# A two-layer attention and mixture-of-experts kernel: the shared expert's silu as one ScalarE function

## The chip, the cores and the metric

The kernel runs on one core of a Trainium2 chip. The metric is the device time of one execution in microseconds (us). A core has TensorE (PE, matmuls; its weight loads are listed as PEld), VectorE (DVE), ScalarE (ACT), GpSimd (POOL) and SyncE (SP, which issues most DMAs). They run side by side, each works off its own instructions in order, and they wait for one another on semaphores.

## The reference, cut to what matters

Two layers, each a cross attention and a feed-forward part with 16 routed experts and one shared expert, over x of (32, 256, 256):

```python
x = x + _L0_xattn_ref(_layernorm(x), ctx_1024, ctx_1024, ...)
x = x + _L0_ffn_ref(_layernorm(x), ...)
x = x + _L1_xattn_ref(_layernorm(x), ctx_1024, mask_BxS2_ik0, ...)
x = x + _L1_ffn_ref(_layernorm(x), ...)
# the part that the change touches, in layer 0 and in layer 1:
shared = jax.nn.silu(xf @ Ws_g.T) * (xf @ Ws_u.T) @ Ws_d.T
shared = jax.nn.silu(xf @ Sg) * (xf @ Su) @ Sd
```

The routed experts come from a sigmoid with groups (layer 0, four of 16) or from a softmax (layer 1, two of 16). Everything is float32.

## The kernel before, in words

Each layer has two phases. The **attention phase** goes over the 32 sequences (256 tokens each): attention, the shared expert, the choice of experts, and the scatter of the normalised rows into a table in memory, sorted by expert. The **expert phase** then runs over tiles of 128 sorted rows (272 in layer 0, 144 in layer 1) and stores the routed results, which layer 1's attention phase and a last loop gather again.

In the attention phase the sequences are worked off in halves: sequence 2u + s has the half (u, s), and s also picks one of two sets of buffers (`X[s]`, `W[s]`, PSUM banks 4s to 4s + 3). A half of the program does a piece of several sequences at once. The table `ORDER` writes out by hand, for each engine and layer, the stages of one half and whose they are: `a` is this half's sequence, `b` the one before, `c` the one before that, `n` the next, `d` and `m` further ones. `run_halves` calls the stages in this order. For ScalarE:

```python
"ACT0": "exp1:b KB:a V:a Q:a xn2:c OT:b xnT2:c aff:c xn1:n th:c OnT:b TH:c MTs:a exp0:a xnT1:n",
"ACT1": "Q:a OT:b xn2:c xnT2:c MTs:a th:c exp0:a TH:c exp1:a xn1:n V:n xnT1:n KB:n",
```

Stages that the prediction speaks of, by line:

- `MTs` (L737): ScalarE copies the transposed row maxima out of PSUM; TensorE's `ST0` (L1312, L1315), the transposed scores of the first eight heads, waits for it.
- `exp0`, `exp1` (L746): ScalarE's exponentials of the scores of eight heads each, two instructions of 120x1024. `exp0` waits for `ST0`; `ST1` waits for `exp0` (it reuses the PSUM banks); `exp1` waits for `ST1`.
- `xn1` (L791): ScalarE normalises the next sequence; it waits for VectorE's `shift1` (L897), which waits for GpSimd's `rstd1` (L621). TensorE's `T1` (L1233) transposes the result, ScalarE's `xnT1` (L701) copies that, and TensorE's `Q` (L1266) projects it. Then come `PV` (L1324) and the scores `S0` (L1290), whose maxima VectorE takes (L918); from them come `MT` (L1299) and the next `MTs`.
- `TH` (L776): ScalarE takes tanh of half the shared expert's gate product in PSUM (128x512). `HS` on VectorE then makes silu and the product in two instructions: (tanh + 1) times the gate product into `HG` (L986), and 0.5 times `HG` times the up product, from PSUM, into `HU` (L989). TensorE's `SH` (L1383) multiplies `HU` with the down weights.
- In layer 0, `OnT` (L758) is ScalarE's copy ahead of `TH`; TensorE's `Wo` (L1349) needs it, and VectorE's `x1` (L954), behind `HS` on VectorE, waits for `Wo`.
- TensorE's `rank` (L1394) waits for VectorE's mask of chosen experts (L1083); it stands in layer 1 between `T1` and `Q`.
- In the expert phase ScalarE uses its silu function directly (L823).

ScalarE can evaluate only functions whose table is loaded; the compiler puts `ACT_TABLE_LOAD` instructions where the next function needs another table.

Of the kernel before, what the change touches and what calls it, by code (L numbers as in the profile page):

```python
# [15 lines left out]
ALU = mybir.AluOpType  # L16
ACT = mybir.ActivationFunctionType
# [53 lines left out]
    "OnT": (1, 0), "Wo": (1, 0), "xb": (1, 1), "x1": (1, 0), "lg": (1, 1), "GU": (2, 2),  # L71
    "nm": (0, 1), "th": (1, 1), "TH": (1, 1), "HS": (1, 1), "SH": (1, 1), "base": (1, 1), "aff": (1, 0),
    "st": (16, 16), "mask": (1, 1), "rank": (1, 1), "slots": (1, 1), "sc": (128, 64),
    "c_ln": (3, 8), "c_at": (5, 5), "c_ff": (1, 2), "c_rt": (26, 13),
}


# [81 lines left out]
def build(nc, a, out):  # L159
    ctx = ExitStack()  # L160

    def sb(name, shape, dt=F32):
        return ctx.enter_context(nc.sbuf_tensor(name, shape, dt))

    def sem(name):
        return ctx.enter_context(nc.semaphore(name))

    with ctx:
        ps = ctx.enter_context(nc.psum_tensor("ps", [P, 8, 512], F32))
# [47 lines left out]
        W = [sb(f"W{s}", [P, H, LQ]) for s in range(2)]  # L217
# [5 lines left out]

        OTb = [W[s][:, 0:4, :] for s in range(2)]
        TH = [W[s][:, 4:6, :] for s in range(2)]
        HG = [W[s][:, 6:8, :] for s in range(2)]
        HU = [W[s][:, 8:10, :] for s in range(2)]
        OnT = [W[s][:, 10:12, :] for s in range(2)]
        xT2 = [W[s][:, 12:14, :] for s in range(2)]
# [32 lines left out]
        sig = {(n, s): sem(f"{n}{s}") for n in PER for s in range(2)}  # L262
# [25 lines left out]
        def at(n, L, u, k=None):  # L288

            per = PER[n][L]  # L290
            return (NIT * PER[n][0] if L else 0) + per * u + (per if k is None else k)
# [386 lines left out]
        def _(e):  # L678
# [14 lines left out]
            def attention_phase(L):  # L693
# [80 lines left out]
                def gates(u, s):  # L774
                    e.wait_ge(sig["GU", s], at("GU", L, u, 1))
                    e.activation(TH[1 - s], ps[:, 4 * (1 - s) + 2, :].rearrange(  # L776
                        "p (c q) -> p c q", c=2), ACT.Tanh, scale=0.5).then_inc(sig["TH", s], 1)

                def values(u, s):
                    e.wait_ge(sig["KV_ps", s], at("KV_ps", L, u))  # L780
# [14 lines left out]
                def with_normalised(u, s):  # L795
# [3 lines left out]
                    for t in range(QT):  # L799
# [4 lines left out]
                stages = {"aff": with_normalised, "xn1": lambda u, s: normalise(u, s, 1), "xn2": lambda u, s: normalise(u, s, 2),  # L804
                          "OT": outputs_T, "xnT1": copy_xT1, "KB": keys, "V": values,
                          "xnT2": copy_xT2, "th": logits, "TH": gates,
                          "Q": queries, "MTs": maxima_T,
                          "exp0": lambda u, s: exps(u, s, 0), "exp1": lambda u, s: exps(u, s, 1)}
# [32 lines left out]
        def _(e):  # L841
            count = {}

            def link(ins, c, s, L, u):

                k = count[c, s] = count.get((c, s), 0) + 1
                ins.then_inc(sig[c, s], 1)
                e.wait_ge(sig[c, s], at(c, L, u, k))
# [33 lines left out]
            def attention_phase(L):  # L882
# [96 lines left out]
                def hidden(u, s):  # L979

                    if L == 0:
                        count["c_ff", s] = 0
                    e.wait_ge(sig["TH", s], at("TH", L, u))
                    g_ps = ps[:, 4 * (1 - s) + 2, :].rearrange("p (c q) -> p c q", c=2)
                    u_ps = ps[:, 4 * (1 - s) + 3, :].rearrange("p (c q) -> p c q", c=2)
                    link(e.scalar_tensor_tensor(out=HG[1 - s], in0=TH[1 - s], scalar=1.0,  # L986
                                                in1=g_ps, op0=ALU.add, op1=ALU.mult), "c_ff", s, L, u)
                    e.wait_ge(sig["GU", s], at("GU", L, u))
                    e.scalar_tensor_tensor(out=HU[1 - s], in0=HG[1 - s], scalar=0.5,  # L989
                                           in1=u_ps, op0=ALU.mult, op1=ALU.mult  # L990
                                           ).then_inc(sig["HS", s], 1)
                    assert count["c_ff", s] == PER["c_ff"][L], count

                def base(u, s):
# [13 lines left out]
                def place(u, s):  # L1008
                    place_rows(L, u, s)
                    assert count["c_rt", s] == PER["c_rt"][L], count  # L1010

                stages = {
                    "out": outputs, "x1": x1, "shift2": shift2, "HS": hidden,
                    "ln1": ln1, "choose": choose, "weigh": lambda u, s: weigh_experts(L, u, s),
                    "shift1": shift1, "base": base, "place": place,
# [527 lines left out]
```

## Time and profile before

| what | value |
|---|---|
| median of 3 runs | 2563.11 us (2562.43 to 2563.28) |
| the profiled execution, its own time | 2561.38 us |
| its span, first to last instruction | 2559.4 us |
| mean granted TensorE clock | 0.93 of full speed |
| PE busy | 2052.9 us, 80% of the span |
| PEld busy | 1596.9 us, 62% |
| DVE busy | 1602.3 us, 63% |
| ACT busy | 1068.9 us, 42% |
| POOL busy | 1010.0 us, 39% |

The shares are averages over four phases with different limits. Layer 0's attention phase lies between about 35 and 750 us, its expert phase follows up to about 1280 us, layer 1's attention phase ends about 2083 us, and its expert phase and the last gathering fill the rest. What bounds a phase is read from its own rounds: which wait ends last there.

### The profile page before, as it was taken

Reading aid. Unit: us, or ns where it says so; the run is one execution under the profiler, and the core shown is the slowest. Engines: PE = TensorE matmul, PEld = TensorE weight load, DVE = VectorE, ACT = ScalarE, POOL = GpSimd, SP = SyncE. Lnnn points to the kernel's source line nnn. Section 1 sums busy time; section 2 is a strip of 40 time slices with the busy share of each in tenths; the row PEclk is TensorE's granted clock in tenths of the full one; section 3 lists DMA queues with packets and bytes.
Section 4 is the critical chain, followed back from the end, with each engine's and each line's share of the span. In section 5 each row is a group of like instructions: output and inputs, shape, how many; then the busy total and the mean of one; then the engine's idle time right before and its main releaser. Section 6 shows DMA issues by size and latency. Waiting matters only on the chain.

```text
span 2559.4 us, 53315 instructions
## 1 busy us (share of the span) xinstructions
PE 2052.9 (80%) x16352; PEld 1596.9 (62%) x16353; DVE 1602.3 (63%) x5293; ACT 1068.9 (42%) x2212; POOL 1010.0 (39%) x1115
## 2 busy tenths in 40 slices
PE   5999999999956999999848888888888849998000
PEld 3777777777735778787636666666666637876000
DVE  3788888888862444444436878888888734444333
ACT  3555555555522333333325554555555513333000
POOL 1344444444445000000054666666666333000666
PEclk9999999999977999999969999999999979999555
DMA  5122222222235444444452333323333144444555
GB/s 204 55 80 80 80 80 75 78 77 78 72 90 149 148 149 148 148 150 150 138 175 68 93 98 96 95 94 100 96 95 97 61 83 148 148 149 137 170 179 167
DMA packets 206441, 292.76 MB, mean 114 GB/s; under 512 B 34229, under 2 KB 155319, under 8 KB 205879
## 3 DMA queue, kind: packets, MB, share of 16 engines
q1 hardware_dynamic: 164199, 185.12, 23.0%
q0 software_dynamic: 37584, 102.81, 12.9%
q10 hardware_dynamic: 4608, 4.20, 1.1%
q8 instruction: 28, 0.46, 0.1%
q14 instruction: 22, 0.18, 0.0%
HBM read 155.69 MB, written 136.33 MB: 114 GB/s over the span
## 4 chain that ended last, share of the span: by engine, by line
PE 53%; POOL 16%; issue 15%; DVE 9%; DMA 4%; ACT 2%; SPq 1%; POOLq 0%; DVEq 0%; ACTq 0%
PE ps L1438 15%; POOL ygath L612 9%; PE ps L1446 7%; POOL xsort L556 4%; PE ps L1374 4%; PE ps L1451 4%; PE ps L1290 3%; PE ps L1312 3%; PE ps L1324 2%; PE ps L1266 2%; PE ps L1349 2%; PE ps L1383 2%; PE ps L1457 2%; DVE mx L918 2%; DMA ygath<-ysort,yidx 1%
## 5 line engine op out<-in xcount | busy, mean ns | idle before, releaser
L1438 PE MATMUL ps<-wgu,ygath 128*128 x1664 | 440.8, 388 | 28.0 <-issue 23.3
L556 POOL DMA_INDIRECT xsort<-xn,xidx x384 | 380.1, 990 | 161.8 <-issue 114.2
L612 POOL DMA_INDIRECT ygath<-ysort,yidx x384 | 376.9, 981 | 152.4 <-issue 99.9
L1178 DVE TENSOR_TENSOR ygath<-ygath,ps 128x128 f32<-128x128 f32 x416 | 119.8, 288 | 441.4 <-ACT ygath L823 441.4
L918 DVE TENSOR_REDUCE mx<-ps 128x16 f32<-128x1920 f32 x128 | 276.0, 2156 | 130.4 <-PE ps L1290 130.3
L1438 PEld LDWEIGHTS ps<-wgu,ygath 128*128 128x128 f32 x1664 | 285.0, 191 | 74.4 <-issue 52.4
L604 POOL CAST yidx<-rows_of 128x8 uint32 (+1 forms) x64 | 12.4, 194 | 682.3 <-SPq L295 680.1
L621 POOL TENSOR_TENSOR rstd<-ve,cst 128x2 f32<-128x2 f32 x128 | 91.8, 717 | 446.3 <-DVE ve L892 444.9
L827 ACT ACTIVATE ygath<-ps 128x256 f32<-128x256 f32 x416 | 159.8, 384 | 230.9 <-PE ps L1451 230.7
L1374 PE MATMUL ps<-W,wsgu 128*128 128x256 f32 x1024 | 253.9, 392 | 0.0
L1446 PE MATMUL ps<-wd,ygath 128*128 x832 | 248.1, 380 | 2.8 <-DVE ygath L1190 2.8
L823 ACT ACTIVATE ygath<-ps 128x128 f32<-128x128 f32 x416 | 115.5, 278 | 301.4 <-PE ps L1438 301.2
L1451 PE MATMUL ps<-cst,ygath 128*128 128x128 f32 x832 | 160.6, 275 | 64.6 <-DMA ygath<-xsort 64.5
L1312 PE MATMUL ps<-Q,KB 32*120 32x256 f32 x2048 | 165.0, 409 | 51.5 <-ACT mxT L737 30.3
L1374 PEld LDWEIGHTS ps<-W,wsgu 128*128 128x128 f32 x1024 | 187.7, 193 | 29.6 <-issue 8.5
L1451 PEld LDWEIGHTS ps<-cst,ygath 128*128 128x128 f32 x832 | 117.5, 142 | 108.0 <-DMA ygath<-xsort 66.3
L1186 DVE COPY ygath<-ps 128x256 f32<-128x256 f32 x416 | 174.6, 420 | 3.5 <-PE ps L1446 3.5
L1446 PEld LDWEIGHTS ps<-wd,ygath 128*128 128x128 f32 x832 | 146.9, 189 | 36.6 <-issue 4.7
L746 ACT ACTIVATE W<-ps,maskT 120x1024 f32<-120x1024 f32 x128 | 135.7, 1111 | 76.6 <-PE ps L1315 76.6
L746 ACT ACTIVATE W<-ps 120x1024 f32<-120x1024 f32 x128 | 124.1, 1021 | 85.0 <-PE ps L1315 83.6
L1312 PEld LDWEIGHTS ps<-Q,KB 32*120 32x120 f32 x2048 | 79.8, 182 | 96.1 <-ACT W L746 45.1
L1290 PE MATMUL ps<-KB,Q 32*128 32x240 f32 x2048 | 134.3, 378 | 6.0 <-DVE mx L918 3.6
(174 smaller groups left out, 3831.1 us busy)
## 6 DMA issues: line engine op xcount, KB each, us to landing
ygath<-xsort SPq DMA_DIRECT2D x416, 128.0 KB, 2.1
ysort<-ygath SPq DMA_DIRECT2D x208, 256.0 KB, 2.3
based<-XO SPq DMA_DIRECT2D x64, 256.0 KB, 2.0
XB<-in_x SPq DMA_DIRECT2D x32, 256.0 KB
wgu<-in_wgu SPq DMA_DIRECT2D x2, 4096.0 KB, 13.9
XB<-based SPq DMA_DIRECT2D x32, 256.0 KB
X<-based SPq DMA_DIRECT2D x32, 256.0 KB
out_x<-X SPq DMA_DIRECT2D x32, 256.0 KB, 2.3
```

The costliest lines, as they stand in the source:

```text
L556: e.indirect_dma_start(out=xsort, in_=xn2[s][:, t, :], in_offset=None, out_offset=bass.IndirectOffsetOnAxis(ap=xidx[s][:, t * 4 + k:t * 4 ...
L612: e.indirect_dma_start(out=ygath[s][:, t * 4 + k, :], out_offset=None, in_=ysort, in_offset=bass.IndirectOffsetOnAxis(ap=yidx[s][:, t * 4 ...
L746: ins = e.activation(W[s][0:LK, HC * r + 2 * j:HC * r + 2 * j + 4, :], ps[0:LK, 4 * s + j:4 * s + j + 2, :].rearrange("p j (h q) -> p (j h ...
L827: e.activation(xtT[r % 2], ps[:, r % 2, 0:D].rearrange("p (c q) -> p c q", c=DC), ACT.Copy).then_inc(eT[h], 1)
L918: e.tensor_reduce(mx[:, r].rearrange("p j t h -> p j (t h)"), ps[:, 4 * s:4 * s + 4, 0:4 * LK].rearrange("p j (x k) -> p j x k", k=LK), AX ...
L1186: e.tensor_copy(yt[q], ps[:, 6 + h, 0:D]).then_inc(eY[h], 1)
L1290: mm = e.matmul(ps[:, 4 * s + j, t * 2 * LK:(t + 1) * 2 * LK], Q[s][rows, r, t * P:(t + 1) * P], KB[s][rows, r].rearrange("p h k -> p (h k)"),
L1312: e.matmul(ps[0:LK, 4 * s + j, h * LQ:(h + 1) * LQ], KB[s][rows, r, h, :], Q[s][rows, r, :], start=True, stop=False)
L1374: mm = e.matmul(ps[:, 4 * (1 - s) + 2 + half, m % 2 * LQ:(m % 2 + 1) * LQ], wsgu[:, c, m * P:(m + 1) * P], xT2[1 - s][:, c, :], start=(c = ...
L1438: mm = e.matmul(ps[:, 2 + h, 0:2 * F], xtT[h][:, c, :], wgu[:, bass.ds(x * (DC * 2 * F) + c * 2 * F, 2 * F)], start=(c == 0), stop=(c == D ...
L1446: e.matmul(ps[:, 6 + h, 0:D], hT[h], wd[:, bass.ds(x * D, D)], start=True, stop=True).then_inc(eD[h], 1)
L1451: mm = e.transpose(ps[:, r % 2, c * P:(c + 1) * P], xt[r][:, c * P:(c + 1) * P], ident)
```

## The change

`TH` computes silu instead of tanh, so that its result is the finished factor; `HS` on VectorE becomes one product of that factor and the up product in PSUM. The buffer `HG` and the semaphore step between the two old instructions go. `HS` now waits for `TH` and for the second half of the gate and up products before its only instruction.

```diff
-    "c_ln": (3, 8), "c_at": (5, 5), "c_ff": (1, 2), "c_rt": (26, 13),
+    "c_ln": (3, 8), "c_at": (5, 5), "c_ff": (0, 1), "c_rt": (26, 13),
...
-        HG = [W[s][:, 6:8, :] for s in range(2)]
...
                 def gates(u, s):
                     e.wait_ge(sig["GU", s], at("GU", L, u, 1))
                     e.activation(TH[1 - s], ps[:, 4 * (1 - s) + 2, :].rearrange(
-                        "p (c q) -> p c q", c=2), ACT.Tanh, scale=0.5).then_inc(sig["TH", s], 1)
+                        "p (c q) -> p c q", c=2), ACT.Silu).then_inc(sig["TH", s], 1)
...
                     e.wait_ge(sig["TH", s], at("TH", L, u))
-                    g_ps = ps[:, 4 * (1 - s) + 2, :].rearrange("p (c q) -> p c q", c=2)
+                    e.wait_ge(sig["GU", s], at("GU", L, u))
                     u_ps = ps[:, 4 * (1 - s) + 3, :].rearrange("p (c q) -> p c q", c=2)
-                    link(e.scalar_tensor_tensor(out=HG[1 - s], in0=TH[1 - s], scalar=1.0,
-                                                in1=g_ps, op0=ALU.add, op1=ALU.mult), "c_ff", s, L, u)
-                    e.wait_ge(sig["GU", s], at("GU", L, u))
-                    e.scalar_tensor_tensor(out=HU[1 - s], in0=HG[1 - s], scalar=0.5,
-                                           in1=u_ps, op0=ALU.mult, op1=ALU.mult
-                                           ).then_inc(sig["HS", s], 1)
+                    e.tensor_tensor(HU[1 - s], TH[1 - s], u_ps, ALU.mult).then_inc(sig["HS", s], 1)
```

The compiler's table loads follow from it. ScalarE's instructions of layer 1's loop, second half, before (W is the tile of exponentials and, in other columns, of `TH`'s result; the bracket names the semaphore):

```order
L746 ISA [waits ST0]
L746 ACTIVATE W<-ps,maskT 120x1024 x2
L776 ACTIVATE W<-ps 128x512 [waits GU0]
L741 REGISTER_ALU
L746 ACTIVATE W<-ps,maskT 120x1024 [waits ST0]
L746 ACTIVATE W<-ps,maskT 120x1024
L791 ACTIVATE xn<-XL,nmr,rstd 128x256 [waits c_ln1]
```

The same place with the change (all lines from here on are one lower):

```order
L745 ISA [waits ST0]
L745 ACTIVATE W<-ps,maskT 120x1024 x2
L775 ACT_TABLE_LOAD
L775 ACTIVATE W<-ps 128x512 [waits GU0]
L740 REGISTER_ALU
L745 ACT_TABLE_LOAD [waits ST0]
L745 ACTIVATE W<-ps,maskT 120x1024 x2
L790 ACTIVATE xn<-XL,nmr,rstd 128x256 [waits c_ln1]
```

In layer 1 both loads stand between the exponentials of `exp0` and those of `exp1`, the second behind the wait for `ST1`.

ScalarE's instructions of layer 0's loop, second half, with the change (before, the two loads are not there):

```order
L757 ACTIVATE W<-ps 128x512 [waits OnT_ps1]
L775 ACT_TABLE_LOAD
L775 ACTIVATE W<-ps 128x512 [waits GU0]
L736 ACTIVATE mxT<-ps 128x256 [waits MT0]
L740 ISA
L745 ACT_TABLE_LOAD
L745 ACTIVATE W<-ps 120x1024 [waits ST0]
```

In layer 0 neither load carries a wait: one stands behind `OnT` and ahead of `TH`, the other behind `MTs` and ahead of `exp0`.

## Rows read from the trace of the kernel before

**Rows 1.** Stretches with regular rounds, layer 1 and layer 0: busy us (instructions).
```profile
core 0: us, PE busy (x) PEld busy (x) DVE busy (x) ACT busy (x) POOL busy (x), PEclk, DMA share, GB/s
1366.43:2037.01 670.58, 578.00 (x5655) 422.22 (x5655) 544.46 (x1624) 353.70 (x639) 415.31 (x446) 1.00 0.30 93
35.48:707.55 672.07, 649.08 (x6115) 505.35 (x6115) 545.09 (x1888) 380.52 (x643) 303.15 (x320) 0.99 0.23 77
```
**Rows 2.** Timeline of ScalarE, layer 1, a late round: start, duration, line, work, [idle before <-releaser].
```profile
1715.79 2.12 ACT L746 ACTIVATE W<-ps,maskT 120x1024 f32<-120x1024 f32 x2 [1.27 <-PE ps L1315]
1717.80 0.60 ACT L776 ACTIVATE W<-ps 128x512 f32<-128x512 f32 x1
1719.43 2.12 ACT L746 ACTIVATE W<-ps,maskT 120x1024 f32<-120x1024 f32 x2 [1.03 <-PE ps L1315]
1721.83 1.09 ACT L791 ACTIVATE xn<-XL,nmr,rstd 128x256 f32<-128x256 f32 x2 [0.28 <-DVE nmr L897]
```
**Rows 3.** ScalarE by line, layer 1's regular rounds: busy us, mean ns | idle before, releaser.
```profile
L791 ACT ACTIVATE xn<-XL,nmr,rstd 128x256 f32<-128x256 f32 x58 | 31.6, 592 | 7.8 <-DVE nmr L897 7.8
L776 ACT ACTIVATE W<-ps 128x512 f32<-128x512 f32 x29 | 17.3, 597 | 0.0
```
**Rows 4.** TensorE by line, the same stretch.
```profile
L1266 PE MATMUL ps<-xnT,wq 128*128 128x256 f32 x232 | 57.3, 390 | 1.2 <-ACT xnT L701 1.2
...
L1394 PE MATMUL ps<-m,mat 128*128 128x16 bf16 x29 | 5.3, 182 | 32.9 <-DVE m L1083 32.9
```
**Rows 5.** Timeline of ScalarE, layer 1, an early round.
```profile
1366.43 0.38 ACT L737 ACTIVATE mxT<-ps 128x256 bf16<-128x256 f32 x1 [4.76 <-PE ps L1299]
...
1368.33 2.12 ACT L746 ACTIVATE W<-ps,maskT 120x1024 f32<-120x1024 f32 x2 [1.18 <-PE ps L1315]
...
1373.97 1.08 ACT L791 ACTIVATE xn<-XL,nmr,rstd 128x256 f32<-128x256 f32 x2
...
1388.71 0.38 ACT L737 ACTIVATE mxT<-ps 128x256 bf16<-128x256 f32 x1 [4.79 <-PE ps L1299]
```
**Rows 6.** Timeline of TensorE in the same early round.
```profile
1376.65 1.99 PE L1266 MATMUL ps<-xnT,wq 128*128 128x256 f32 x8 [0.58 <-ACT xnT L701]
```
**Rows 7.** Timeline of ScalarE, layer 0, one round.
```profile
317.42 1.94 ACT L746 ACTIVATE W<-ps 120x1024 f32<-120x1024 f32 x2 [1.45 <-PE ps L1315]
...
333.74 0.60 ACT L758 ACTIVATE W<-ps 128x512 f32<-128x512 f32 x1 [1.44 <-PE ps L1341]
334.23 0.59 ACT L776 ACTIVATE W<-ps 128x512 f32<-128x512 f32 x1
...
337.31 0.38 ACT L737 ACTIVATE mxT<-ps 128x256 bf16<-128x256 f32 x1 [2.48 <-PE ps L1299]
```
**Rows 8.** Timeline of VectorE in the same round of layer 0.
```profile
335.84 0.68 DVE L986 SCALAR_TENSOR_TENSOR W<-W,ps 128x512 f32<-128x512 f32 x1
...
336.56 0.69 DVE L989 SCALAR_TENSOR_TENSOR W<-W,ps 128x512 f32<-128x512 f32 x1
...
337.20 0.69 DVE L954 TENSOR_TENSOR X<-ps,XL 128x512 f32<-128x512 f32 x1
```
**Rows 9.** Timeline of TensorE in the same round of layer 0.
```profile
335.27 1.89 PE L1349 MATMUL ps<-wo,W 128*128 128x256 f32 x8
```
**Rows 10.** ScalarE by line, whole run: the table loads of the expert phases.
```profile
L823 ACT ACT_TABLE_LOAD x2 | 2.6, 1283 | 0.0
```
**Rows 11.** Timeline of ScalarE round one of these loads.
```profile
790.13 0.38 ACT L827 ACTIVATE ygath<-ps 128x256 f32<-128x256 f32 x1 [1.28 <-PE ps L1451]
790.53 1.28 ACT L823 ACT_TABLE_LOAD   x1
791.84 0.28 ACT L823 ACTIVATE ygath<-ps 128x128 f32<-128x128 f32 x1
```
**Rows 12.** Timeline of VectorE in layer 1's late round.
```profile
1719.97 0.69 DVE L989 SCALAR_TENSOR_TENSOR W<-W,ps 128x512 f32<-128x512 f32 x1
...
1721.63 0.16 DVE L897 SCALAR_TENSOR_TENSOR nmr<-mv,rstd 128x2 f32<-128x2 f32 x1 [0.98 <-POOL rstd L621]
```

## The prediction

> **What bounds the kernel now.** I read the span by stretches first, then one round of each layer on the timelines, then the waits of those rounds by line. Only the two attention phases change, so their regular rounds are what counts. The stretch of layer 1 is cut from one start of `MTs` to another with 29 rounds between them: 670.58 us, 23.12 us each; that of layer 0 has 31 rounds, 30 of them with `TH`, in 672.07 us, 21.68 each [rows 1]. The granted clock is full in both (1.00 and 0.99 of 2.4 GHz), and I leave it there. Layer 0's TensorE is busy for 97% of its stretch and VectorE for 81%. In layer 1 TensorE has 86%, VectorE 81%, and ScalarE only 53%. No share says who waits for whom there, so I follow a chain.
>
> In layer 1 the chain runs through ScalarE. `exp0` ends at 1715.79 + 2.12 = 1717.91; `TH` starts within its end and is over at 1718.40; `exp1` then waits 1.03 us for `ST1`, starts at 1719.43, 1.52 us after `exp0`'s end, and `xn1` follows at 1721.83 after a wait of 0.28 for VectorE [rows 2]. Over the 29 rounds that wait of `xn1` is 7.8 us, 0.27 per round, and `TH` never waits [rows 3]. Behind `xn1`, TensorE does `T1`, then stands still for VectorE's mask in `rank` (32.9 us, 1.13 per round), and almost never waits for `xnT1` before `Q` (1.2 us in all) [rows 4]. So a late round has some cover between `exp1` and `Q`: ScalarE may be late by a part of a microsecond before `Q` is late.
>
> How much cover, an early round shows, in which nothing but this chain sets the pace. `xn1` starts at 1373.97, 3.52 us after `exp0`'s end at 1370.45, right behind `exp1`; the next `MTs` comes 22.28 us after the one before [rows 5]; and `Q` does wait for `xnT1`, 0.58 us [rows 6]. So ScalarE's and TensorE's own loop (`exp0`, `exp1`, `xn1`, `T1`, `xnT1`, `Q`, `PV`, `S0`, maxima, `MT`, `MTs`, `ST0`) takes 22.28 us, the late rounds take 23.12 because VectorE and GpSimd set them, and the cover is 0.84 us.
>
> In layer 0 the chain is TensorE's. `exp0` has waited 1.45 us for `ST0` when it starts, and `MTs` has waited 2.48 us behind `TH` [rows 7]. On VectorE the two instructions of `HS` run from 335.84 to 337.25 and `x1` follows at 337.20 [rows 8]; but `Wo`, which `x1` needs, ends at 335.27 + 1.89 = 337.16 [rows 9].
>
> **The cost of a table load.** A load takes 1283 ns [rows 10]. It starts 0.02 us after the instruction before it ends (790.51 to 790.53), and the next ACTIVATE starts 0.03 after the load's end (791.81 to 791.84) [rows 11]. I take 1.33 us for each load with these edges. The rows show no further time for emptying the engine on either side of it.
>
> The Trainium skill says otherwise: its page "ScalarE: Activation LUTs", section "What ACT_TABLE_LOAD costs", adds a drain of about 1.38 us to each load and counts 2.66 us for a switch; by that, as an estimate, the sum below would be about 118 us larger (80 in layer 1, 38 in layer 0). The trace agrees with its 1283 ns and shows no drain.
>
> **Layer 1, part by part.** *Loads.* From `exp0`'s end: 0.02 + 1.28 + 0.03 to `TH`, 0.60 for it (0.597 for tanh over 128x512 [rows 3]; silu over 128x128 takes 0.28 [rows 11], which bounds it from below, and I take tanh's time as the same engine's row of the same shape), 0.02 + 1.28 + 0.03 for the second load, so `exp1` starts 3.26 us after `exp0`'s end where it was 1.52. The second load carries the wait for `ST1`, but `ST1` is done 1.5 us after `exp0`, so that wait is over when the load is reached. ScalarE hides nothing of it: `exp1` and `xn1` are queued behind. That is 1.74 us per round on the chain that the early round shows, so its loop becomes 22.28 + 1.74 = 24.02 us. This is longer than 23.12, so ScalarE's chain becomes the bound, and the 0.84 of cover is used up: 0.90 us per round remains. For 29 rounds: 29 x 24.02 - 670.58 = **26.0 us more**.
>
> *VectorE.* It loses an instruction of 0.68 and gets one that I cost like the second, 0.69. The product can start when `TH` ends, 1.92 us after `exp0`'s end, or 1719.83 on the old round's clock, and ends near 1720.6; the old pair ended at 1719.97 + 0.69 = 1720.66, and the next instruction waited for GpSimd until 1721.63 [rows 12]. So VectorE saves nothing that anybody waits for. If nothing else held, its saving would be 0.69 x 29 = 20 us; I take 0, since the wait behind it is longer than the saving, and because in the new round VectorE and GpSimd have time to spare (24.02 against 23.12). `SH` gets its input at the same time as before.
>
> *The end of the phase.* After the last `exp1` the pipeline empties; 0 to 1.74 us of the last delay stays. The two more loads of silu there, and one for the last softmax's exp, fall into waits for matmuls. I take 1 us.
>
> **Layer 0.** *The exp's load.* It stands between `MTs` and `exp0`. 1.33 us fits into the 1.45 that `exp0` waits there [rows 7], with 0.12 to spare: 0. If a load were 0.1 longer than I think, up to 30 x 0.1 = 3 us would appear from here on. *The silu's load.* `OnT` ends at 334.34, so `TH` runs from 335.67 to 336.27 instead of 334.23 to 334.82. `MTs` starts at 337.31 and stays there. VectorE, ready for `HS` at 335.84, waits until about 336.30, and its one instruction is over at 336.99 instead of 337.25. *VectorE's saving* is therefore 0.26 us per round, and `x1` cannot use it: `Wo` ends at 337.16, and `x1` started at 337.20. That leaves 0.04 x 30, about 1 us, by the trace's modelled end of the matmul; were `Wo` really done earlier, up to 0.26 x 30 = 8 us. I take 0, since the listed end is the only row on it.
>
> The loads that open the expert phases go away (2 x 1.28 us); they ran while the pipeline was filling, and I cost them at 0, at most 2.6 us saved.
>
> **Sum.** 26 + 1 + 0 = 27 us more than the profiled execution's 2561.38, or 2588.4 us. The median of the three runs, 2563.11, lies 1.7 above that execution; I forecast **2590 us** as a median, 1.05% slower. About 5 us (0.2%) is what a measurement of this kernel can tell from no change.
>
> The forecast's own bounds: from below, 8 us saved in layer 0, 2.6 at the expert phases, and 0.1 per round in layer 1 if the loads overlap their neighbours, 3 us: 2577. From above, 0.1 us more per load: two loads on the chain of 29 rounds, 6 us, and 3 to 6 in layer 0: 2602.
>
> **Rivals.** *1. The loads stay hidden in layer 1.* ScalarE idles almost half of that stretch, `xn1` had 0.27 of wait and TensorE 1.13 in `rank`, together 1.40 of the 1.74. If `Q` could use all of the latter, 0.34 x 29 = 10 us would remain, and with layer 0's 8 us back, about 2565: no change. Against it: TensorE's wait in `rank` does not cover `xnT1`, which must follow `T1` and takes 0.60, and the early round shows the loop closed by just that wait.
>
> *2. VectorE's saving decides (faster).* VectorE is busy for 81% in both stretches. If its second instruction and not `Wo` held back `x1` in layer 0, each of 30 rounds would lose 0.26 us there, and up to 0.69 if silu were ready in time; with layer 1's loads covered as in rival 1, the result is 2563 - 8 to 2563 - 21, say 2552. It decides from the point where `x1` starts right at `HS`'s end, before `Wo`'s end as listed, and `Q` no later than before. For it speaks only that `x1` abuts `HS` in the trace; against it, that `Wo` ends 0.04 before `x1` as well.
>
> *3. A switch between two busy stretches costs twice the row.* The one load whose edges I read came in a filling pipeline. With 1.28 us more for each: 2 x 1.28 x 29 = 74 in layer 1; in layer 0 `exp0` comes 1.28 - 0.12 = 1.16 late, 35 over 30 rounds: 2590 + 109 = 2699 us. For it speaks no row; against it, the 0.02 and 0.03 us on either side of the load. The drain of the Trainium skill's page "ScalarE: Activation LUTs" would have this shape.
>
> That the change doesn't do what it says is excluded for the loads: the order of ScalarE's instructions shows them.
>
> **Chances.** Forecast 0.82, rival 1 0.08, rival 2 0.06, rival 3 0.04. The range runs from 2577 to 2602, the forecast's own bounds, and leaves out the rest. Faster by over 0.2%: 0.06 (rival 2). Within 0.2%: 0.08 (rival 1). Slower: 0.86.
>
> **What would show it.** Right: in layer 1 `exp1` starts 3.2 to 3.3 us after `exp0`'s end, `xn1` follows with no wait for VectorE, `Q` waits for `xnT1`, VectorE's mask is no longer what `rank` waits for, and rounds take 24.0 us; in layer 0 `exp0` still waits for `ST0` (about 0.1) and rounds stay at 21.7. Wrong: `xn1` or `rank` still waiting for VectorE in layer 1 (rival 1), layer 0's rounds shorter than 21.5 (rival 2), or a gap of over 0.1 us beside the loads (rival 3).

## The result and the profile after

The changed kernel takes 2585.74 us, a median of 4 executions (2583.51 to 2586.1), the one before 2563.2 us (2562.43 to 2566.2): 1.0084 times as long, interval 1.0066 to 1.0101, or 22.5 us more. The profiled executions take 2586.1 and 2561.38 us, and their spans 2584.3 and 2559.4: 24.9 us more. Layer 1's 29 regular rounds alone take 26.8 us more; the rest of the span takes 1.9 less.

The two stretches of [rows 1], cut in the same way, with the columns given there:

```profile
1363.27:2060.63 697.36, 582.98 (x5655) 426.93 (x5655) 519.72 (x1595) 428.44 (x697) 408.86 (x446) 1.00 0.29 89
35.04:704.94 669.90, 648.72 (x6115) 505.42 (x6115) 527.49 (x1858) 458.67 (x701) 303.40 (x320) 0.99 0.23 78
```

Layer 1 goes from 670.58 to 697.36 us, so its mean round goes from 23.12 to 24.05 (the median round from 23.15 to 24.02). ScalarE is busy 74.7 us longer there, which is its 58 loads of 1.283 (74.4). Layer 0 becomes 2.2 us shorter, though ScalarE is busy 78 us longer. Cut by starts of `MTs` and by ScalarE's first and last instruction of the expert phases, the other pieces of the span are: before layer 0's rounds 0.4 less, from them to the expert phase 0.3 less, layer 1's first two rounds 0.2 less, the end of layer 1's phase 1.3 more (67.66 to 69.00). The expert phases stay within 0.2.

A late round of layer 1 on ScalarE's timeline, beside [rows 2]:

```profile
1723.96 0.39 ACT L736 ACTIVATE mxT<-ps 128x256 bf16<-128x256 f32 x1 [4.95 <-PE ps L1293]
...
1725.95 2.12 ACT L745 ACTIVATE W<-ps,maskT 120x1024 f32<-120x1024 f32 x2 [1.27 <-PE ps L1309]
1728.09 1.28 ACT L775 ACT_TABLE_LOAD   x1
1729.38 0.60 ACT L775 ACTIVATE W<-ps 128x512 f32<-128x512 f32 x1
1730.00 1.28 ACT L745 ACT_TABLE_LOAD   x1
1731.29 2.12 ACT L745 ACTIVATE W<-ps,maskT 120x1024 f32<-120x1024 f32 x2
1733.30 1.08 ACT L790 ACTIVATE xn<-XL,nmr,rstd 128x256 f32<-128x256 f32 x2
...
1747.99 0.38 ACT L736 ACTIVATE mxT<-ps 128x256 bf16<-128x256 f32 x1 [4.94 <-PE ps L1293]
```

`exp0` ends at 1728.07 and `exp1` starts at 1731.29, 3.22 us later where it was 1.52. From `exp0` to `xn1` no row has a bracket: nothing is waited for, ScalarE itself is the chain. The round is 1747.99 - 1723.96 = 24.03 us. TensorE in the same round:

```profile
1734.44 0.66 PE L1227 MATMUL ps<-cst,xn 128*128 128x128 f32 x4 [1.28 <-ACT xn L790]
...
1735.78 1.99 PE L1260 MATMUL ps<-xnT,wq 128*128 128x256 f32 x8 [0.58 <-ACT xnT L700]
```

By line, in the whole stretch, TensorE (against [rows 4]):

```profile
L1260 PE MATMUL ps<-xnT,wq 128*128 128x256 f32 x232 | 60.5, 405 | 16.7 <-ACT xnT L700 16.7
...
L1388 PE MATMUL ps<-m,mat 128*128 128x16 bf16 x29 | 5.0, 173 | 0.0
```

and ScalarE (against [rows 3]):

```profile
L775 ACT ACT_TABLE_LOAD x29 | 37.2, 1283 | 0.5
L745 ACT ACT_TABLE_LOAD x29 | 37.2, 1283 | 0.5
L790 ACT ACTIVATE xn<-XL,nmr,rstd 128x256 f32<-128x256 f32 x58 | 31.4, 594 | 0.0
...
L775 ACT ACTIVATE W<-ps 128x512 f32<-128x512 f32 x29 | 17.3, 597 | 0.3
```

What waited for VectorE no longer does: `xn1` (7.8 us of waits before, now 0.0) and `rank` (32.9, now 0.0). `Q` now waits for `xnT1` in each round, 16.7 / 29 = 0.58 us; before, that wait of 0.58 [rows 6] came to 1.2 us in all [rows 4], two rounds' worth. With silu `TH` takes 597 ns, as long as with tanh [rows 3]. VectorE, in turn, waits for the silu and then does `shift1` without a wait:

```profile
1730.13 0.69 DVE L985 TENSOR_TENSOR W<-W,ps 128x512 f32<-128x512 f32 x1 [0.55 <-ACT W L775]
1730.73 0.15 DVE L896 SCALAR_TENSOR_TENSOR nmr<-mv,rstd 128x2 f32<-128x2 f32 x1
```

The 29 rounds are not alike. Nine take 23.75 to 23.85 us, 18 take 24.02 or 24.03, and two take 25.50 and 25.41. The interval from `exp0` to `exp1` is 3.22 in each of them. The first two kinds differ in one row: VectorE's conversion of the row maxima to bf16 (`CAST`, L928), two instructions from which `MT` and the next `MTs` come. The second of the two takes 0.35 to 0.42 us in each of the 18 rounds and 0.17 in the others. VectorE and GpSimd in a round of 24.03:

```profile
1746.81 0.50 DVE L928 CAST mx<-mx 128x16 bf16<-128x16 f32 x2
```
```profile
1746.37 0.94 POOL L611 DMA_INDIRECT ygath<-ysort,yidx  x1 [0.30 <-issue]
```

and in one of 23.78:

```profile
1555.10 0.25 DVE L928 CAST mx<-mx 128x16 bf16<-128x16 f32 x2
```
```profile
1554.76 0.94 POOL L611 DMA_INDIRECT ygath<-ysort,yidx  x1 [0.30 <-issue]
```

The long cast ends at 1747.31, just when GpSimd's last gather issue does (1746.37 + 0.94), and so it is in all 18 rounds: the second cast starts 0.53 to 0.60 us into that issue and ends within 0.01 of its end. In six of the nine shorter rounds it starts 0.43 to 0.53 into the issue, in the other three behind it, and is not lengthened. In the two longest rounds TensorE's `Q` takes 3.68 and 2.94 us instead of 1.99 (and in the second `PV` 2.62 instead of 1.93); why, stays open.

Layer 0's round, ScalarE (against [rows 7]):

```profile
311.37 0.60 ACT L757 ACTIVATE W<-ps 128x512 f32<-128x512 f32 x1 [1.21 <-PE ps L1335]
311.99 1.28 ACT L775 ACT_TABLE_LOAD   x1
313.28 0.60 ACT L775 ACTIVATE W<-ps 128x512 f32<-128x512 f32 x1
314.94 0.38 ACT L736 ACTIVATE mxT<-ps 128x256 bf16<-128x256 f32 x1 [1.06 <-PE ps L1293]
315.34 1.28 ACT L745 ACT_TABLE_LOAD   x1
316.78 1.94 ACT L745 ACTIVATE W<-ps 120x1024 f32<-120x1024 f32 x2 [0.15 <-PE ps L1309]
```

Its VectorE and TensorE (against [rows 8, 9]):

```profile
314.03 0.69 DVE L985 TENSOR_TENSOR W<-W,ps 128x512 f32<-128x512 f32 x1 [0.47 <-ACT W L775]
314.83 0.69 DVE L953 TENSOR_TENSOR X<-ps,XL 128x512 f32<-128x512 f32 x1
```
```profile
312.90 1.89 PE L1343 MATMUL ps<-wo,W 128*128 128x256 f32 x8
```

Both loads lie in waits here: `MTs` still waits 1.06 for TensorE, `exp0` still 0.15. `HS` ends at 314.72, `Wo` at 312.90 + 1.89 = 314.79, and `x1` starts 0.04 behind `Wo`.

### The profile page after: what moved, and what is told of

It is laid out like the page before. It is cut to its first block, busy times and chain, and to the rows that moved or that the text cites. A ratio compares the mean times of both kernels' runs of the same rounds, so it can differ in the third digit from the quotient of the medians.

```text
span 2584.3 us, 53321 instructions
## 1 busy us (share of the span) xinstructions
PE 2057.8 (80%) x16352; PEld 1601.7 (62%) x16353; DVE 1555.5 (60%) x5229; ACT 1228.4 (48%) x2334; POOL 1003.8 (39%) x1115
## 4 chain that ended last, share of the span: by engine, by line
PE 62%; DVE 11%; ACT 11%; issue 9%; DMA 4%; POOL 3%; SPq 1%; DVEq 0%; POOLq 0%; ACTq 0%
PE ps L1432 15%; PE ps L1440 7%; PE ps L1368 5%; PE ps L1260 5%; DVE mx L917 4%; PE ps L1318 4%; ACT W L745 4%; PE ps L1306 4%; PE ps L1284 4%; PE ps L1445 4%; POOL ygath L611 3%; PE ps L1227 2%; PE ps L1343 2%; PE ps L1377 2%; PE ps L1451 2%
## 5 line engine op out<-in xcount | busy, mean ns | idle before, releaser
L1432 PE MATMUL ps<-wgu,ygath 128*128 x1664 | 441.2, 388 | 27.8 <-issue 23.1
L611 POOL DMA_INDIRECT ygath<-ysort,yidx x384 | 370.9, 966 | 152.4 <-issue 99.9
L1227 PE MATMUL ps<-cst,xn 128*128 128x128 f32 x512 | 86.6, 293 | 85.1 <-ACT xn L790 85.1
L1260 PE MATMUL ps<-xnT,wq 128*128 128x256 f32 x512 | 128.7, 396 | 18.8 <-ACT xnT L700 18.8
```

The source lines that it names most:

```text
L611: e.indirect_dma_start(out=ygath[s][:, t * 4 + k, :], out_offset=None, in_=ysort, in_offset=bass.IndirectOffsetOnAxis(ap=yidx[s][:, t * 4 ...
L1260: mm = e.matmul(ps[:, 4 * s + 1, i * LQ:(i + 1) * LQ], wq[:, c, i * P:(i + 1) * P], xnT[s][:, c, :], start=(c == 0), stop=(c == DC - 1))
L1432: mm = e.matmul(ps[:, 2 + h, 0:2 * F], xtT[h][:, c, :], wgu[:, bass.ds(x * (DC * 2 * F) + c * 2 * F, 2 * F)], start=(c == 0), stop=(c == D ...
```

## The experiments

**The theory**: ScalarE's two loads in layer 1 make the whole loss, since that chain has become the bound; VectorE's saved instruction is worth nothing. **The rivals**: GpSimd and VectorE, which set layer 1's rounds before, still matter after it; or part of the loss or gain lies in layer 0.

Each experiment is compared with the kernel before on its own chip; that took 2558.43 us (e1 to e4), 2558.43 (e5 to e8), 2559.33 (f1 to f3) and 2557.74 (f4). "Layer 1's rounds" are the 29 from the third start of `MTs` on.

### One layer at a time

The change in layer 0 alone:

```diff
-    "c_ff": (1, 2)
+    "c_ff": (0, 2)
-    ACT.Tanh, scale=0.5
+    ACT.Silu if L == 0 else ACT.Tanh, scale=1.0 if L == 0 else 0.5
+    if L == 0:
+        e.wait_ge(sig["GU", s], at("GU", L, u))
+        e.tensor_tensor(HU[1 - s], TH[1 - s], u_ps, ALU.mult).then_inc(sig["HS", s], 1)
+    else:
...
```

> The change in layer 0 alone; layer 1 keeps tanh and two instructions. Theory (layer 0's loads fit into waits, VectorE's shorter work lets x1 start about 0.08 us earlier in every second round): layer 0's regular rounds take about 670 us instead of 672, layer 1's 670.6 as before, time 2558 to 2562. Rival (loads cost something in layer 0 too, and the 2 us less in the changed kernel's layer 0 is chance): 2564 or more, layer 0's rounds 672 or more.

Measured: 2541.39 us, ratio 0.9947 (0.9926 to 0.9967). This missed by some 17 us, and not in the layer that was changed: layer 0's rounds take 669.75 us, but layer 1's, whose code is the old one, take 653.51 instead of 670.58, most of them 22.4 to 22.5 each. Seven of the ten executions lie at 2536 to 2543 us and three at 2555 to 2557.

The change in layer 1 alone (the same edit with `L == 1`, and `c_ff` as (1, 1)):

> The change in layer 1 alone. Theory (both loads stand on ScalarE's chain between exp0 and exp1, whose loop of 22.28 us grows by 1.74): rounds of 24.02 us, regular rounds of layer 1 696 to 698 us, layer 0's 672, time 2588 to 2590, some 2 to 3 us above the whole change. Rival (part of the loss comes from layer 0 or from the phase borders): 2570 to 2582.

Measured: 2586.09 us, ratio 1.0109 (1.0092 to 1.0126); the median round of layer 1 is 24.02, that of the full change. The loss is layer 1's alone. The total lies 2 to 4 us under the expectation, but the kernel before is 4.8 us faster on this chip than in the runs of the result: against it the loss is 27.7 us, where the expectation amounts to 25 to 27.

### The loads and the product apart

The one product with tanh in place of silu, so without loads:

```diff
-    "c_ff": (1, 2)
+    "c_ff": (0, 1)
-    link(e.scalar_tensor_tensor(out=HG[1 - s], in0=TH[1 - s], scalar=1.0, ...
-    e.scalar_tensor_tensor(out=HU[1 - s], in0=HG[1 - s], scalar=0.5, ...
+    e.tensor_tensor(HU[1 - s], TH[1 - s], u_ps, ALU.mult).then_inc(sig["HS", s], 1)
```

> VectorE's saving by itself: tanh stays, so no table is loaded, and VectorE makes one product (the shared expert's factor is tanh instead of silu; the step from tanh to silu is left out). Theory: VectorE's 0.69 us is waited for by nobody in layer 1 (GpSimd's chain sets its 23.15 us) and only by 0.08 us in every second round in layer 0: 2558 to 2563, layer 1's rounds 670 us. Rival (VectorE's length matters): 20 us or more off, 2543 or less.

Measured: 2545.24 us, ratio 0.9961 (0.9942 to 0.9979), again in two groups of executions (seven at 2540 to 2546, three at 2558 to 2559). Another miss, of the same kind as e1's: in the profiled execution layer 1's rounds, from the third of them on, take 23.13 to 23.17 us until one round stalls (26.28), and 22.41 to 22.45 from then on, but for the last two (22.26 and 22.25). So layer 1 has two paces, with the same code.

The loads with the two old instructions on VectorE:

```diff
-    "p (c q) -> p c q", c=2), ACT.Tanh, scale=0.5)
+    "p (c q) -> p c q", c=2), ACT.Silu)
```

> The loads with VectorE's old two instructions: silu in place of tanh in the kernel before, whose two instructions then work on a factor that is not theirs (the shared expert's value is another one). Theory: layer 1 as with the whole change (24.02 us per round); in layer 0 HS starts 0.46 us later and ends 0.46 later than before, behind Wo, and x1 with it: up to 0.46 x 30 = 14 us on layer 0, total 2592 to 2606. Rival (layer 0's rounds are set by TensorE alone, VectorE's lateness there is free): layer 0's rounds stay at 670 to 673, total 2586 to 2590.

Measured: 2589.7 us, ratio 1.0123 (1.0106 to 1.0139). Layer 1's rounds take 23.78 us and 24.02 in turn (23.88 in the mean), the two lengths that the change has too, and as there only the longer ones have a long cast of the maxima: VectorE's saved instruction buys nothing there. In layer 0 the rounds take 675.08 us, 5 more than with the one product. The second instruction is over at 318.02 in one round, after `Wo`'s listed end at 317.38, and `x1` starts 0.45 to 0.57 behind `Wo` in each round instead of 0.04. That is 0.46 more in the mean, or 14 us in 30 rounds, as the theory had it, but only 5 show, more than half of them in three rounds of 23.1 to 23.3. So most of the lateness is free, as the rival said, but not all of it.

### The loads moved, and GpSimd's queue

`TH` ahead of `MTs` in layer 1, where ScalarE waits anyway:

```diff
-    "ACT1": "Q:a OT:b xn2:c xnT2:c MTs:a th:c exp0:a TH:c exp1:a xn1:n V:n xnT1:n KB:n",
+    "ACT1": "Q:a OT:b xn2:c xnT2:c TH:c MTs:a th:c exp0:a exp1:a xn1:n V:n xnT1:n KB:n",
```

> The changed kernel with one stage moved on ScalarE in layer 1: TH ahead of MTs, where ScalarE waits 4.7 us for MT; the silu's load falls into that wait, the exp's load stands behind MTs, ahead of th, and only a little of it delays exp0 (about 0.1 to 0.2 us); nothing stands between exp0 and exp1. Theory (the loss is where the loads stand, not that they are made): ScalarE's loop is 22.3 to 22.5 us, below GpSimd's and VectorE's 23.15, layer 1's rounds go back to 23.1, 671 us, time 2559 to 2564. Rival (each load costs wherever it stands, through ScalarE's total work): layer 1's rounds stay above 23.6, 2575 or more.

Measured: 2562.04 us, ratio 1.001 (0.9994 to 1.0025). ScalarE's timeline in a late round:

```profile
1724.08 1.28 ACT L775 ACT_TABLE_LOAD   x1
1728.11 0.60 ACT L775 ACTIVATE W<-ps 128x512 f32<-128x512 f32 x1 [2.75 <-PE ps L1368]
1728.77 0.38 ACT L736 ACTIVATE mxT<-ps 128x256 bf16<-128x256 f32 x1
1729.17 1.28 ACT L769 ACT_TABLE_LOAD   x1
1730.46 0.44 ACT L769 ACTIVATE th<-ps,rt 128x16 f32<-128x16 f32 x2
1730.79 2.12 ACT L745 ACTIVATE W<-ps,maskT 120x1024 f32<-120x1024 f32 x2
1734.43 2.12 ACT L745 ACTIVATE W<-ps,maskT 120x1024 f32<-120x1024 f32 x2 [1.52 <-PE ps L1309]
1736.71 1.09 ACT L790 ACTIVATE xn<-XL,nmr,rstd 128x256 f32<-128x256 f32 x2 [0.16 <-DVE nmr L896]
```

The first load runs in the wait for TensorE's gate product, the second in the wait for `ST0`; `exp1` waits for `ST1` and `xn1` for VectorE, and the rounds are back at 23.15. The loss was therefore the loads' place between `exp0` and `exp1`. The ten executions spread from 2552 to 2568 us; only one was profiled. The order pays 7.6 us at the end of the phase (67.66 to 75.29), where `th` stands behind a `TH` that waits up to 4.0 us, and behind a load.

GpSimd's `rstd1` ahead of the four DMA issues of `scatter`, in the kernel before:

```diff
-    "Pool1": "rstd1:a xb:a rstd2:c gather:m scatter:d",
+    "Pool1": "xb:a rstd2:c gather:m rstd1:n scatter:d",
```

> The kernel before with one stage moved on GpSimd in layer 1: rstd1 ahead of the scatter of the rows, so that VectorE's shift1 does not wait behind four indirect DMAs. Theory (late rounds of layer 1 are set by GpSimd's queue and VectorE, 0.84 us above ScalarE's and TensorE's own loop of 22.28): rounds of 22.3 to 22.6 us, layer 1's regular rounds about 650 us, time 2541 to 2550. Rival (the 23.15 has another cause): 2560 or more.

Measured: 2541.3 us, ratio 0.9935 (0.9918 to 0.9951); layer 1's rounds take 651.99 us. So VectorE and GpSimd did set the late rounds before the change.

Both moves in the changed kernel:

> The changed kernel with both moves, TH ahead of MTs on ScalarE and rstd1 ahead of the scatter on GpSimd. Theory: both loads covered, layer 1's rounds 22.3 to 22.6 us, layer 0 2 us shorter: 2538 to 2548, faster than before by 0.6 to 1.0%. Rival (ScalarE's added 2.6 us per round become the bound once GpSimd no longer is): rounds above 23, 2555 or more.

Measured: 2544.56 us, ratio 0.9943 (0.9926 to 0.996). Layer 1's rounds take 651.22 us (22.38 to 22.64 each), no more than e6's 651.99 without any loads: in these places both loads are hidden, also where VectorE and GpSimd no longer set the round. The end of the phase costs 7.0 us here as well (67.66 to 74.64). And `rstd1` moved in the changed kernel, with `TH` where the change has it:

> The changed kernel with GpSimd's move alone. Theory (with the loads ScalarE's chain of 24.02 us sets layer 1's rounds, and GpSimd has time to spare): no change against the changed kernel, 2583 to 2588, rounds 24.0. Rival (GpSimd's queue still sets a part of the 24.0): 5 us or more faster than the changed kernel.

Measured: 2582.58 us, ratio 1.0097 (1.008 to 1.0114), against 1.0084 for the change without the move: the times show no gain. In the profiles layer 1's rounds take 693.94 us, 3.4 less than with the change (697.36), where the kernel before gains 18.6 by the same move. GpSimd's order still counts for that little: none of these rounds has a cast of the maxima over 0.23 us, and but for two stalls of 25.4 and 25.5 they take 23.75 to 23.88.

### Why the old layer 1 has two paces

One row differs most between the two paces. In the kernel before, VectorE's conversion of the chosen experts' numbers (`CAST`, L1079, in `choose`) takes 0.96 us in 26 of the 29 rounds; by line, in layer 1's rounds with shapes kept apart:

```profile
L1079 DVE CAST mt<-ru 128x4 f32<-128x4 uint32 x29 | 26.6, 917 | 1.0
```

In the changed kernel the same line is short:

```profile
L1073 DVE CAST mt<-ru 128x4 f32<-128x4 uint32 x28 | 4.7, 169 | 1.0
```

VectorE and then GpSimd in a late round of the kernel before:

```profile
1906.85 0.16 DVE L897 SCALAR_TENSOR_TENSOR nmr<-mv,rstd 128x2 f32<-128x2 f32 x1 [0.98 <-POOL rstd L621]
...
1908.34 0.17 DVE L1077 FIND_INDEX8 ru<-rt 128x8 uint32<-128x16 f32 x1
1908.55 0.96 DVE L1079 CAST mt<-ru 128x4 f32<-128x4 uint32 x1
```
```profile
1905.09 0.97 POOL L556 DMA_INDIRECT xsort<-xn,xidx  x1 [0.30 <-issue]
1906.09 0.73 POOL L621 TENSOR_TENSOR rstd<-ve,cst 128x2 f32<-128x2 f32 x1
1908.22 1.27 POOL L633 TENSOR_TENSOR XL<-XL,bv_bc 128x512 f32<-128x512 f32 x1 [1.40 <-ACT xn L791]
1912.12 0.70 POOL L621 TENSOR_TENSOR rstd<-ve,cst 128x2 f32<-128x2 f32 x1 [2.63 <-DVE ve L892]
```

GpSimd's `xb` (L633, which adds a bias once `xn1` has read its input) ends at 1909.49, the cast at 1909.51. In e1's profile the cast comes first, on VectorE:

```profile
1909.54 0.17 DVE L1085 CAST mt<-ru 128x4 f32<-128x4 uint32 x1
```

and GpSimd's `xb` after it:

```profile
1909.85 1.27 POOL L633 TENSOR_TENSOR XL<-XL,bv_bc 128x512 f32<-128x512 f32 x1 [2.04 <-ACT xn L792]
```

By these rows I argue that the pace holds itself. `rstd1` comes right behind the last `scatter` issue, `shift1` right behind `rstd1`, `xn1` right behind `shift1` and `xb` right behind `xn1`, 1.37 us after `shift1`'s start; VectorE's cast comes 1.70 after it, inside `xb`. The 0.79 us that it loses delay `x1` and with it `rstd2` (the second normalisation of the sequence), for which GpSimd waits (2.63 us in the last row) ahead of its eight gathers and four scatters; so the next `rstd1` is late as well, and `xn1` waits for `shift1` again. A round in which `xn1` follows `exp1` instead puts `xb` behind the cast, and then the next does so too.

Two moves of `xb` behind `rstd2` were to show it, in the kernel before and on top of e1:

```diff
-    "Pool1": "rstd1:a xb:a rstd2:c gather:m scatter:d",
+    "Pool1": "rstd1:a rstd2:c xb:a gather:m scatter:d",
```

> The kernel before with one stage moved on GpSimd in layer 1: xb (the bias added to XL, 1.26 us) behind rstd2 instead of ahead of it, so that it no longer runs while VectorE casts the chosen experts' numbers. rstd1 stays behind the scatter. Theory (the late rounds' 23.15 us hold 0.79 us in which VectorE's cast stands behind GpSimd's xb, a collision that keeps itself up because xb starts a fixed time after VectorE's shift1): the cast takes 0.17 us in all rounds, rounds of 22.3 to 22.6, time 2536 to 2546. Rival (GpSimd's queue with the scatter ahead of rstd1 is what sets the 23.15): rounds stay at 23.1, 2555 to 2563.

> The change in layer 0 alone together with the late xb in layer 1. Theory: layer 1's rounds 22.3 to 22.6 us in every execution, layer 0 2 us shorter, no two groups of times any more: 2534 to 2542. Rival: two groups of times as in the first run with the change in layer 0 alone (2536 to 2543 and 2555 to 2557).

Measured: 2561.53 us, ratio 1.0009 (1.0 to 1.0019), and 2560.44 us, 0.9999 (0.9989 to 1.0009). Both missed, though the rivals' numbers came true by another cause. By line in f1, the cast has its short time in every round, but another copy on VectorE (L1127, the packed rows' numbers in `place`, 178 ns before) has taken its place:

```profile
L1127 DVE COPY meta<-mt 128x24 f32 x26 | 23.1, 887 | 5.7 <-DVE mt L1126 5.7
...
L1079 DVE CAST mt<-ru 128x4 f32<-128x4 uint32 x29 | 4.9, 170 | 1.0
```

On GpSimd `xb` then runs from 1726.40 to 1727.68 in one round, and that copy from 1726.82 to 1727.71. The collision was moved, not removed, and `xb` now also delays the gathers. The two groups of e1's executions are gone in f2 (2557 to 2563).

So the length of `xb` was taken away instead: in layer 1 it adds the bias to one column.

```diff
-    e.tensor_tensor(XL[s][:], XL[s][:], bc(bv_bc[:], 1, QT), ALU.add
+    e.tensor_tensor(XL[s][:, 0, 0:1], XL[s][:, 0, 0:1], bv_bc[:, 0:1], ALU.add
```

> The kernel before with GpSimd's xb in layer 1 cut from 512 columns to one (the value bias is left out in the others), in its old place, where GpSimd has waits on both sides. Theory (in the late rounds VectorE's cast of the chosen experts' numbers, 0.96 us instead of 0.17, stands behind xb, and the 0.79 us lie on the loop of VectorE and GpSimd): the cast takes 0.17 us in all rounds, rounds of 22.3 to 22.6 us, time 2537 to 2546 in every execution. Rival (the loop of VectorE and GpSimd takes 23.1 us by its own queue): rounds stay above 23, 2555 or more.

Measured: 2539.44 us, ratio 0.9931 (0.9913 to 0.9948). Layer 1's rounds take 651.59 us, 19.0 less, with the cast at 0.17 in each:

```profile
L1079 DVE CAST mt<-ru 128x4 f32<-128x4 uint32 x31 | 5.3, 171 | 1.1
```

A shorter `xb` also takes work off GpSimd, which could have been the reason. GpSimd's rows of one round speak against it:

```profile
1911.40 0.18 POOL L633 TENSOR_TENSOR XL<-XL,bv_bc 128x1 f32<-128x1 f32 x1 [1.40 <-ACT xn L791]
...
1914.50 0.69 POOL L621 TENSOR_TENSOR rstd<-ve,cst 128x2 f32<-128x2 f32 x1 [2.92 <-DVE ve L892]
```

GpSimd waits for VectorE behind `xb` here as it did before (2.92 us, then 2.63), and what it waits for comes 3.10 us after `xb`'s start instead of 3.90 (1912.12 - 1908.22): 0.80 earlier, the cast's lost time. And e1 runs at 22.4 to 22.5 with the whole `xb`. That settles the collision. That the slower executions of e1 and e3 are those in which it holds from end to end is argued from e3's profile, which shows both paces in one execution; none of the slower ones was profiled.

### A version that beats both

The change in layer 0 alone, with e6's order on GpSimd in layer 1:

> The change in layer 0 alone together with rstd1 ahead of the scatter in layer 1. Theory: as the kernel before with that move (2541), less 1 to 2 us from layer 0: 2537 to 2542. Rival (layer 0's gain was chance): 2541 to 2545.

Measured: 2539.68 us, ratio 0.9921 (0.9904 to 0.9939), and one group of executions (2538 to 2542). It beats the kernel before and the changed one. Its interval overlaps that of e6 (0.9918 to 0.9951), so what layer 0's change adds to e6's order is not shown by it.

## Why the prediction was right, by its steps

The forecast, 2590 us, stands 4 above the median of 2585.74; the profiled execution takes 24.7 us longer where the sum said 27. Two rows of TensorE in the early round on which the forecast rests [rows 5, 6], `SH` and `T1`:

```profile
1373.64 1.89 PE L1383 MATMUL ps<-wsd,W 128*128 128x256 f32 x8
1375.37 0.60 PE L1233 MATMUL ps<-cst,xn 128*128 128x128 f32 x4
```

- **Layer 1's chain** (+26.0): +26.8. The mechanism is right: the interval from `exp0`'s end to `exp1` is 3.22 (3.26 forecast), e2 shows that the loss is layer 1's alone, and e5 and e7 that it hangs on the loads' place. That the median round, 24.02, and the total fit so closely is partly luck. The early round was read as one "in which nothing but this chain sets the pace", but its `T1` did not wait for `xn1`; it stood behind TensorE's `SH` (the rows above). It starts 1.40 us after `xn1` there (1373.97 to 1375.37) and 1.14 with the change, where it waits for `xn1` alone (1733.30 to 1734.44). So the chain had 0.26 us of cover that the forecast left out, and its loop grows by 1.50, from 22.28 to 23.78, not by 1.74; 29 such rounds would have cost 19.0 us. The cast of the maxima beside GpSimd's gather issue adds 0.24 in 18 rounds (4.4), and the two stalls some 3.4. The forecast has neither. Each sign named for the forecast is there: no wait of `xn1` and `rank` for VectorE, one of `Q` for `xnT1`.
- **The cover of 0.84 us** was right as a size and named the right engines, VectorE and GpSimd, but not why they were slow: most of it was the collision of `xb` and the cast, which the prediction didn't look for. Without it (f4) the rounds fall by 19.0 / 29 = 0.66 us. Against a layer 1 without it (e1 and f4: 653.5 and 651.6 us) the two loads cost 697.4 less that, 44 to 46 us; the change pays only 26.8 because the delay of `xn1` and `xb` also ends the collision, worth 17 to 19.
- **VectorE's saving in layer 1** (0): 0. e4's rounds with the old pair take the same two lengths, 23.78 and 24.02.
- **The end of the phase** (+1): +1.3 in this profile; in e2, e4 and e8, which have the loads in the same place, it is 3.4 and 3.6 more and 0.15 less.
- **Layer 0** (0, bounds -8 and +3): -2.2 in these two profiles. The part that holds in all is smaller. Without the first round, which varies, the rounds take 648.7 to 650.7 us in five profiled kernels with the old code of layer 0 and 647.1 to 648.5 in eight with the one product (seven with the loads, and e3): 1.4 us between the means. It fits the step that was put at "0.04 x 30, about 1 us": `x1` now starts 0.04 behind `Wo`'s listed end in each round, where it was 0.12 in every second one (0.08 x 15 = 1.2). The exp's load leaves a wait of 0.15 (0.12 forecast). No run tests by itself that this step is the reason.
- **The loads of the expert phases** (0): 0.
- **Rival 1**, loads hidden: fell. `rank`'s wait for VectorE did vanish (32.9 to 0.0), but TensorE stands for `xn1` and `xnT1` instead.
- **Rival 2**, VectorE's saving decides: fell in layer 0, where `Wo` ends after `HS`; the median round there is 21.52, just above the 21.5 that was named as its sign. In e4, with the loads and two instructions, `HS` does end after `Wo`, and even then only 5 us are lost.
- **Rival 3**, a second price per switch: fell. Between the busy stretches of `exp0` and `exp1` the load starts 0.02 us after the instruction before it (1728.07 to 1728.09), and the next function starts 0.01 after its end. The Trainium skill's page "ScalarE: Activation LUTs", section "What ACT_TABLE_LOAD costs", adds a drain to each load. The 58 loads in layer 1's rounds show none.

## What to carry to other kernels

A table load costs its 1.28 us only where its engine is the chain: put the function that needs another table beside a wait of that engine, not between two instructions that the chain runs through, and look at what is then queued behind it. An engine's saved instruction is worth what its next wait leaves over, here nothing in layer 1, and in layer 0 a few microseconds at most. A round in which one chain seems to set the pace needs a look at every step for a second wait behind the first: here one step was held by TensorE's own queue, and 0.26 us a round of cover went unseen. Where one short instruction takes five times its usual time, find what runs on the other engines in just that interval: such a row, not a share of busy time, explained the two paces, and it shows too in the rounds of 24.02.

## What the runs showed of the hardware

A small VectorE cast or copy (0.17 or 0.18 us) that comes while GpSimd runs an elementwise instruction of 1.27 us ends 0.02 to 0.04 us after that instruction, mostly 0.86 to 0.97 us long (L1079 before, L1127 in f1). Beside one of GpSimd's gather issues (0.94) a cast of 0.17 took 0.35 to 0.42 in 18 rounds of the changed kernel and ended with the issue. In the kernel before, VectorE's search for indices (`FIND_INDEX8`, 0.17), which runs while `xb` does, isn't lengthened. The Trainium skill's page "SBUF — State Buffer", section "Who interferes with whom", says that VectorE and GpSimd share a pair of ports that one takes for a whole instruction while the other is fully blocked, and that copies and casts are among the instructions that can take it; these rows agree, to a few hundredths of a microsecond.

What I hadn't expected is that such a collision keeps itself up over a whole phase: a delay of 0.79 us in a loop between two engines makes the next round meet at the same place, and a single stall (26.28 us in e3) can end it, though one of 24.56 in the kernel before did not. The same code thus ran at 23.15 or at 22.43 us a round, and an edit in layer 0 moved layer 1's time by 17 us.
